# First fetch of one tile, fewer repeated products, and the last quad's projections in two banks

## The chip, the cores and the metric

The kernel runs on one core of one Trainium2 chip. The metric is the device time of one execution, in microseconds (us); the median of several executions is compared.

## The reference

The input is 64 images of 224 x 224 x 3 in float32. Each image is cut into 14 x 14 patches of 16 x 16 x 3 pixels, and each patch (768 numbers) is projected to a token of 192: `h = patches @ W + b`, 196 tokens for an image. Two residual blocks follow.

```
h = h + attn(layernorm(h))
h = h + ffn(layernorm(h))

attn: z = softmax over the 196 tokens of x @ W_A, for 12 heads
      out[i] = sum over j of z[(j - i) mod 196] / 196 * V[j],  V = x @ W_V
      result = out @ W_proj + b_proj
ffn:  Xn = X / |X|, logits = Xn @ slots (8 experts x 4 slots)
      D = softmax of logits over the tokens, C = softmax over the 32 slots
      per slot: gelu(D-weighted sum of Xn @ W_down + b) @ W_up + b
      result = C-weighted sum over the slots
```

The token mixing of `attn` is a circular correlation, so the kernel does it in the frequency domain. All of it is float32.

## The kernel before

**Tiles and quads.** The embedding works on tiles: 64 rows of patches by 2 patches make 128 tokens, 98 tiles in all. VectorE transposes a tile's pixels into `x_t` (`turn`), TensorE multiplies it by `w_tok` in six products (`embed`), each of which the trace shows as two passes, and VectorE adds the bias into `h_rows` (`rows`). Seven tiles make a group, which DMAs move to `h`, the layout by images (`move_h`). The two blocks work on quads of four images, 16 quads, numbered 0 to 15.

**The start.** The first 18 tiles are embedded ahead of the first step. Their pixels come in chunks, listed in `CHUNKS` as (group, first tile, end); each chunk has a semaphore of its own, and `turn` waits for it at its first tile. `fetch_first` issues a chunk in eight DMAs, four of them from SP and four from ScalarE's queue. ScalarE's queue also carries `w_tok`, the first of all, and `b_tok`, right behind its half of the first chunk; TensorE waits for both before its first product.

**Steps.** The engines run written-out programs that meet only by semaphores. In step s TensorE, ScalarE, VectorE and GpSimd work on the attention of quad s, the norm and the forward transform of quad s + 1, and the experts of quad s - 1. TensorE's order in a step (line 1297 on) is fixed, and up to seven tiles stand in it, at places t = 0 to 6. The 98 tiles run out in step 12. From there `keep_warm` (line 1092) repeats six products of an old tile into a bank that nobody reads, at the places that `WARM` names: t = 5 in steps 12, 13 and 14, t = 0 in steps 13, 14 and 15. At t = 0 the repeat stands between `head_coefs` and `turn_units`, at t = 5 between `expert_up` and `head_tokens`.

**The end of a step.** For image i, `inverse` leaves a spectrum in bank I, ScalarE copies the sine half (`mixed_sine`), VectorE forms sums and differences in `mix` (`mixed_sums`, lines 832 and 833), ScalarE rounds them to `mix_t_hi` (`mixed`), GpSimd takes the rest (`mixed_low`, line 491), TensorE projects (`project`, into bank J), and VectorE adds the result to h and takes its statistics (`residual`, lines 842 and 847). All four images use bank J, so `project(i)` waits for `residual(i - 1)`. For the last quad the moments of images 0 to 2 are taken after residual(2) (`moments_of`), ahead of the hidden blocks (`hidden_blocks`, line 920) and of residual(3).

**The heads of the next quad.** `turn_heads`, `head_tokens` and `turn_soft` stand at the end of a step, with a copy on ScalarE (line 580), a maximum on VectorE (line 804), an exponential on ScalarE and a scaling on VectorE between them. GpSimd's roots (`roots_of`, line 496) end the second norm of quad s; VectorE uses them in `scale_of` (line 870). GpSimd's power (`rstd`, line 458) belongs to the first norm of quad s + 1.

After step 15, `last_step` does the experts of quad 15 alone.

Of the kernel before, what the change touches and what calls it, by code (L numbers as in the profile page):

```python
# [21 lines left out]
DIM = 192  # L22
# [157 lines left out]
def build(nc, x, tok_b, pack, w_v_in, w_p_in, w_tok_in, out):  # L180
    ctx = ExitStack()
    with ctx:
# [98 lines left out]
        s_x_first = [sem(f"s_x_first{i}") for i in range(5)]  # L281
# [71 lines left out]
        CHUNKS = ((0, 0, 3), (0, 3, HT), (1, 0, 3), (1, 3, HT), (2, 0, LEAD))  # L353
# [47 lines left out]

        split = ((w_v, w_v_parts), (w_p, w_p_parts))
# [4 lines left out]
        def _(sp):  # L407
# [32 lines left out]
            fetch_first(sp, 4, (0,))  # L440
            sp.wait_ge(s_rows, HT)
# [110 lines left out]
        def _(act):  # L552
# [165 lines left out]
            for chunk in range(1, 5):  # L718
                fetch_first(act, chunk, (1,))
# [16 lines left out]
        def _(dve):  # L736
# [88 lines left out]
            def mixed_sums(k, i):  # L825

                b = k * QI + i
                dve.wait_ge(s_sine, b + 1)
                after(dve, s_mix_lo, b - 1)
                even = I[0:CH, 0:2 * TOK].rearrange("p (s c t) -> p s c t", s=2, c=2)[:, :, 0, :]  # L830
                odd = sine[i % 2][:, :, :]
                nc.vector.tensor_tensor(mix[i % 2][:, :, 0:HALF], even, odd, ALU.add)
                nc.vector.tensor_tensor(mix[i % 2][:, :, HALF:TOK][:, :, ::-1], even, odd, ALU.subtract).then_inc(s_ms, 1)

            def residual(k, i):
                b, q = k * QI + i, k % 2
                if b == 0:
                    dve.wait_ge(s_turn, FILL)
                if i == 0 and k >= 2:
# [3 lines left out]
                                        J[0:HALF, 0:2 * DIM].rearrange("p (c d) -> p c d", c=2),  # L843
# [225 lines left out]
        def _(pe):  # L1069
# [20 lines left out]
            WARM = {12: (5,), 13: (0, 5), 14: (0, 5), 15: (0,)}  # L1090
# [86 lines left out]
            def project(k, i):  # L1177
# [4 lines left out]
                after(pe, s_h1, b)  # L1182
                for c in range(2):
                    tk = slice(c * HALF, (c + 1) * HALF)
                    dst, (hi, lo), (w_hi, w_lo) = J[0:HALF, c * DIM:(c + 1) * DIM], mix_parts[i % 2], w_p_parts
                    mm_parts(dst, (hi[0:CH, 0, tk], lo[0:CH, 0, tk]), (w_hi[0:CH, 0, :], w_lo[0:CH, 0, :]), stop=False)

                    mm(dst, hi[:, 1, tk], w_hi[:, 1, :], start=False, stop=False)
                    mm(dst, hi[:, 1, tk], w_lo[:, 1, :], start=False, stop=False)
                    last = mm(dst, lo[0:CH, 1, tk], w_hi[0:CH, 1, :], start=False)  # L1190
# [92 lines left out]
            def step(s):  # L1283
# [5 lines left out]
                def tile(t):  # L1289
# [4 lines left out]
                    elif 12 <= s < QUADS and t in WARM[s]:  # L1294
                        keep_warm()
# [130 lines left out]
```

## Time and profile before

| | us |
|---|---|
| median of 3 executions | 639.32 |
| lowest and highest | 639.18, 641.9 |
| the profiled execution | 636.43 |
| its span, first to last instruction | 634.4 |
| TensorE busy in the span | 601.9 (95%) |
| VectorE, ScalarE, GpSimd busy | 466.8, 358.7, 341.7 |

The profile has a row for each instruction. Busy time of TensorE is modelled and its matmuls are pipelined, so that a busy engine is not one at its peak. The granted clock is the share of TensorE's full clock (2.4 GHz) that the chip allowed; 0.50 is the lower of its two levels. Over the whole span it is 0.989. `[0.74 <-POOL mix_t_lo L491]` at the end of a row says that the engine had been idle for 0.74 us before it, and that what ended this was GpSimd's work of line 491.

### The profile page before, as it was taken

What the parts mean: (1) busy time and instruction counts of PE and PEld (TensorE: products, weight loads), DVE (VectorE), ACT (ScalarE), POOL (GpSimd) and SP (SyncE); (2) the same over time, 40 slices, a digit from 0 to 9 for tenths busy, and PEclk for the clock granted to TensorE, in tenths of its full rate; (3) what the DMA queues carried; (4) which work ended last, traced back from release to release, by engine and by line L of the source; (5) the groups of instructions that cost most, each with busy time, mean ns of one, the idle gap of its engine ahead of it and who ended that gap; (6) DMA issues with size and microseconds to landing.
All of it is one profiled execution on the core that took longest, in us unless ns stands there. A gap on an engine that the chain in (4) does not pass through costs nothing.

```text
span 634.4 us, 16604 instructions
## 1 busy us (share of the span) xinstructions
PE 601.9 (95%) x6142; PEld 558.8 (88%) x6142; DVE 466.8 (74%) x1401; ACT 358.7 (57%) x883; POOL 341.7 (54%) x364
## 2 busy tenths in 40 slices
PE   2999999999999999999999999999999999999984
PEld 2998889899999999999998999999998998898863
DVE  1684768787877878787878878787878778695752
ACT  0022436656565665655656675655566577686562
POOL 0035656465564646556465646557465658686420
PEclk9999999999999999999999999999999999999968
DMA  9976482826437382644538247113730212110111
GB/s 252 262 197 138 92 174 43 184 60 132 97 69 151 69 176 61 134 100 96 125 68 184 58 84 163 28 28 74 153 69 11 60 20 55 24 41 2 39 37 40
DMA packets 39421, 61.08 MB, mean 96 GB/s; under 512 B 4589, under 2 KB 36270, under 8 KB 36526
## 3 DMA queue, kind: packets, MB, share of 16 engines
q1 hardware_dynamic: 34792, 53.68, 38.9%
q10 hardware_dynamic: 4550, 6.35, 3.7%
q8 instruction: 49, 0.80, 0.5%
q14 instruction: 30, 0.25, 0.1%
HBM read 40.75 MB, written 9.63 MB: 79 GB/s over the span
## 4 chain that ended last, share of the span: by engine, by line
PE 71%; POOL 9%; issue 9%; DVE 5%; ACT 2%; DMA 2%; ACTq 1%; DVEq 0%; POOLq 0%
PE bank L1071 65%; POOL mix_t_lo L491 4%; PE bank L1202 3%; POOL sumdif L466 2%; POOL sumdif L467 2%; DMA x_raw<-in_x 1%; ACT xln L561 1%; POOL u_spec L485 1%; ACTq L388 1%; DVE h_rows L933 1%; POOL sm L458 1%; DMA h<-h_rows 1%; DVE st L773 1%; PE bank L1136 1%; PE bank L1123 1%
## 5 line engine op out<-in xcount | busy, mean ns | idle before, releaser
L1071 PE MATMUL bank<-w_tok,x_t 128*128 128x192 f32 x1278 | 231.9, 333 | 13.8 <-DVE x_t L750 12.0
L1071 PEld LDWEIGHTS bank<-w_tok,x_t 128*128 128x128 f32 x1278 | 208.6, 192 | 21.2 <-DMA b_tok<-in_tok_b 12.0
L491 POOL TENSOR_TENSOR mix_t_lo<-mix,mix_t_hi 96x392 fp32r<-96x392 f32 x64 | 65.4, 1021 | 87.6 <-ACT mix_t_hi L609 87.4
L750 DVE STREAM_TRANSPOSE x_t<-x_raw 128x768 f32<-128x768 f32 x94 | 90.6, 966 | 14.1 <-DMA x_raw<-in_x 14.0
L485 POOL TENSOR_TENSOR u_spec<-v_own,v_cross 98x384 f32<-98x384 f32 x64 | 64.2, 1003 | 26.9 <-DVE v_cross L821 26.7
L496 POOL TENSOR_TENSOR sm<-sm,halves 98x16 f32<-98x16 f32 (+2 forms) x17 | 47.0, 2763 | 56.9 <-DVE sm L865 56.9
L478 POOL TENSOR_TENSOR spec_lo<-spec,spec_hi 96x392 fp32r<-96x392 f32 x64 | 64.6, 1019 | 23.5 <-DVE sm L875 22.6
L561 ACT ACTIVATE xln<-h,sm 98x192 f32<-98x192 f32 x128 | 62.6, 540 | 23.9 <-DVE sm L799 23.7
L1071 PE MATMUL bank<-w_p_hi,mix_t_hi 96*98 96x192 f32 (+1 forms) x256 | 69.9, 273 | 1.6 <-POOL mix_t_lo L491 0.7
L1071 PE MATMUL bank<-w_v_hi,spec_hi 96*98 96x192 f32 x256 | 67.8, 265 | 1.8 <-DVE v_cross L821 1.4
L762 DVE TENSOR_TENSOR h_rows<-bank,b_tok 128x192 f32<-128x192 f32 x98 | 33.9, 346 | 47.5 <-PE bank L1071 47.4
L620 ACT ACTIVATE xn<-h_rows,sm 98x192 f32<-98x192 f32 x128 | 61.2, 542 | 13.4 <-DVE sm L875 13.4
L1071 PE MATMUL bank<-w_p_hi,mix_t_lo 96*98 96x192 f32 x256 | 64.8, 253 | 0.0
L1071 PE MATMUL bank<-w_v_hi,spec_lo 96*98 96x192 f32 x256 | 64.7, 253 | 0.0
L1071 PE MATMUL bank<-w_p_lo,mix_t_hi 96*98 96x192 f32 (+1 forms) x256 | 64.5, 252 | 0.0
L1071 PE MATMUL bank<-w_v_lo,spec_hi 96*98 96x192 f32 x256 | 64.4, 252 | 0.0
L458 POOL TENSOR_TENSOR sm<-sm,neg_halves 98x8 f32<-98x8 f32 x16 | 26.4, 1647 | 67.5 <-DVE sm L794 67.5
L1071 PE MATMUL bank<-pack,u_spec 98*96 98x98 f32 x512 | 54.2, 248 | 0.0
L842 DVE TENSOR_TENSOR h_rows<-bank,h 98x384 f32<-98x384 f32 x64 | 35.2, 550 | 25.3 <-PE bank L1071 25.3
L1071 PEld LDWEIGHTS bank<-w_p_hi,mix_t_hi 96*98 96x98 f32 (+1 forms) x256 | 41.9, 164 | 12.2 <-issue 6.1
L1071 PEld LDWEIGHTS bank<-pack,u_spec 98*96 98x96 f32 x512 | 50.2, 164 | 0.9 <-issue 0.9
L1071 PE MATMUL bank<-pack,sumdif 98*96 98x98 f32 x512 | 49.1, 248 | 0.4 <-ACT spec_hi L572 0.4
(121 smaller groups left out, 1285.2 us busy)
## 6 DMA issues: line engine op xcount, KB each, us to landing
x_raw<-in_x SPq DMA_DIRECT2D x88, 336.0 KB, 8.0
out<-h_rows SPq DMA_DIRECT2D x60, 147.0 KB
h<-h_rows SPq DMA_DIRECT2D x224, 36.8 KB
x_raw<-in_x SPq DMA_DIRECT2D x16, 144.0 KB, 8.1
x_raw<-in_x SPq DMA_DIRECT2D x8, 192.0 KB, 10.8
x_raw<-in_x ACTq DMA_DIRECT2D x8, 192.0 KB, 12.6
x_raw<-in_x ACTq DMA_DIRECT2D x8, 144.0 KB, 9.7
pack<-in_pack ACTq DMA_DIRECT2D x1, 1004.0 KB
```

What stands on the lines that cost most here:

```text
L458: nc.gpsimd.tensor_tensor(sm[:, 1, :, :], sm[:, 3, :, :], neg_halves[0:HALF, :, :], ALU.pow).then_inc(s_rstd, 1)
L478: nc.gpsimd.tensor_tensor(lo[:, :, :], spec[i][:, :, :], hi[:, :, :].bitcast(F32), ALU.subtract).then_inc(s_spec_lo, 1)
L485: nc.gpsimd.tensor_tensor(u_spec[i % 2][:, :, :], v_own[i % 2][:, :, :], v_cross[i % 2][:, :, :], ALU.add).then_inc(s_u, 1)
L491: nc.gpsimd.tensor_tensor(lo[0:CH, :, :], mix[i % 2][:, :, :], hi[0:CH, :, :].bitcast(F32), ALU.subtract).then_inc(s_mix_lo, 1)
L496: nc.gpsimd.tensor_tensor(sm2[:, 5:7, :, images], sm2[:, 2:4, :, images], halves[0:HALF, :, :, images], ALU.pow).then_inc(s_root, 1)
L561: last = nc.scalar.activation(xln[i][:, c, :], h[k % 3][:, c, i, :], ACT.Identity, bias=sm[:, 4, c, i:i + 1], scale=sm[:, 1, c, i:i + 1])
L620: last = nc.scalar.activation(xn[:, i, c, :], h1[:, c, q * QI + i, :], ACT.Identity, bias=sm2[:, 4, c, i:i + 1], scale=sm2[:, 1, c, i:i + 1])
L750: nc.vector.transpose(x_t[n % XT][:, :, :, :].rearrange("p c u t -> p u c t"), src[:, :, :, at].rearrange("p u r (s x) -> p s u r x", s=2) ...
L762: nc.vector.tensor_tensor(h_rows[g % ROWBUFS][:, j, :], src[:, 0:DIM], b_tok[:, :], ALU.add).then_inc(s_rows, 1)
L842: nc.vector.tensor_tensor(h1[:, :, q * QI + i, :], J[0:HALF, 0:2 * DIM].rearrange("p (c d) -> p c d", c=2), h[k % 3][:, :, i, :], ALU.add) ...
L1071: return nc.tensor.matmul(dst, lhsT, rhs, start=start, stop=stop, **kw)
L1202: last = nc.tensor.transpose(F[i % 2][0:CH, at:at + HALF], xn[:, i, c, s * CH:(s + 1) * CH], ident[0:HALF, 0:HALF])
```

## The change

Three parts. The first chunk is cut into one of one tile and one of two, so that there are six chunks. The six repeats of `keep_warm` in steps 12 to 15 issue three products each and not six. In the last quad, projections 1 and 3 go to bank A[0] and 0 and 2 stay in J; each waits for the residual that last read its own bank (projection 1 for the coefficients, which were in A[0]), and VectorE does the fourth `mixed_sums` ahead of residual(1).

```diff
-        CHUNKS = ((0, 0, 3), (0, 3, HT), (1, 0, 3), (1, 3, HT), (2, 0, LEAD))
+        CHUNKS = ((0, 0, 1), (0, 1, 3), (0, 3, HT), (1, 0, 3), (1, 3, HT), (2, 0, LEAD))
...
+        def projected(k, i):
+
+            return A[0] if k == QUADS - 1 and i % 2 else J
...
+            fetch_first(sp, 5, (0,))
...
-            for chunk in range(1, 5):
+            for chunk in range(1, 6):
                 fetch_first(act, chunk, (1,))
...
                 nc.vector.tensor_tensor(mix[i % 2][:, :, HALF:TOK][:, :, ::-1], even, odd, ALU.subtract).then_inc(s_ms, 1)
+                if (k, i) == (QUADS - 1, QI - 1):
+
+                    summed(k, 1)
 
             def residual(k, i):
+                if (k, i) != (QUADS - 1, 1):
+                    summed(k, i)
+
+            def summed(k, i):
                 b, q = k * QI + i, k % 2
...
-                                        J[0:HALF, 0:2 * DIM].rearrange("p (c d) -> p c d", c=2),
+                                        projected(k, i)[0:HALF, 0:2 * DIM].rearrange("p (c d) -> p c d", c=2),
...
-            WARM = {12: (5,), 13: (0, 5), 14: (0, 5), 15: (0,)}
+            WARM = {12: {5: 3}, 13: {0: 3, 5: 3}, 14: {0: 3, 5: 3}, 15: {0: 3}}
...
                 pe.wait_ge(s_mix_lo, b + 1)
-                after(pe, s_h1, b)
+                if k < QUADS - 1 or i == 0:
+                    after(pe, s_h1, b)
+                elif i == 1:
+                    pe.wait_ge(s_coef, k + 1)
+                else:
+                    pe.wait_ge(s_h1, b - 1)
...
-                        keep_warm()
+                        keep_warm(WARM[s][t])
```

The order of ScalarE's DMA queue at the very start of the program, before (x_raw0 and x_raw1 are the pixels of groups 0 and 1; the tiles of group 2 go to h1_rows):

```order
L715 DMA w_tok<-in_w_tok 128x1152
L370 DMA x_raw0<-in_x 32x4x288 x4
L717 DMA b_tok<-in_tok_b 128x192
L370 DMA x_raw0<-in_x 32x4x384 x4
L370 DMA x_raw1<-in_x 32x4x288 x4
```

and with the change:

```order
L720 DMA w_tok<-in_w_tok 128x1152
L370 DMA x_raw0<-in_x 32x4x96 x4
L722 DMA b_tok<-in_tok_b 128x192
L370 DMA x_raw0<-in_x 32x4x192 x4
L370 DMA x_raw0<-in_x 32x4x384 x4
L370 DMA x_raw1<-in_x 32x4x288 x4
```

The tiles of index 1 and 2 have moved behind b_tok, in pieces of 192 floats; the first chunk has pieces of 96 floats. SP's queue changes in the same way, without w_tok and b_tok.

TensorE in step 14 at place t = 5, before (zh and zh_t are the head scores of the next quad, hid_blk the experts' hidden values, w_tok and x_t0 the repeat):

```order
L1123 MATMUL bank2<-pack,zh 98x128 x2
L1071 MATMUL bank7<-pack,hid_blk 128x192 x2
L1071 MATMUL bank0<-w_tok,x_t0 128x192 x6
L1071 MATMUL bank1<-pack,zh_t 128x196 x2
L1071 MATMUL bank3<-y,c_t 98x192
```

and with the change:

```order
L1135 MATMUL bank2<-pack,zh 98x128 x2
L1083 MATMUL bank7<-pack,hid_blk 128x192 x2
L1083 MATMUL bank0<-w_tok,x_t0 128x192 x3
L1083 MATMUL bank1<-pack,zh_t 128x196 x2
L1083 MATMUL bank3<-y,c_t 98x192
```

Only the count of the repeat differs.

VectorE in step 15, from the scaling of the combine weights to residual(2), before (bank5 is J, bank1 is A[0], mix1 holds the sums of images 1 and 3):

```order
L911 TENSOR_TENSOR c_n<-c_s,c_m 98x256
L916 TENSOR_SCALAR xs<-bank7,d_m 128x192
L842 TENSOR_TENSOR h1_rows<-bank5,h0 98x2x192
L847 BN_STATS st2<-h1_rows 98x6 x2
L832 TENSOR_TENSOR mix1<-bank4,sine1 96x2x98
L833 TENSOR_TENSOR mix1<-bank4,sine1 96x2x98
L842 TENSOR_TENSOR h1_rows<-bank5,h0 98x2x192
L847 BN_STATS st2<-h1_rows 98x6 x2
```

and with the change:

```order
L923 TENSOR_TENSOR c_n<-c_s,c_m 98x256
L928 TENSOR_SCALAR xs<-bank7,d_m 128x192
L837 TENSOR_TENSOR mix1<-bank4,sine1 96x2x98
L838 TENSOR_TENSOR mix1<-bank4,sine1 96x2x98
L854 TENSOR_TENSOR h1_rows<-bank1,h0 98x2x192
L859 BN_STATS st2<-h1_rows 98x6 x2
L854 TENSOR_TENSOR h1_rows<-bank5,h0 98x2x192
L859 BN_STATS st2<-h1_rows 98x6 x2
```

The sums of image 3 have moved ahead of residual(1), and residual(1) reads bank1.

## Rows read from the trace of the kernel before

**Rows 1.** Page, chain that ended last, shares of the span by engine

```profile
PE 71%; POOL 9%; issue 9%; DVE 5%; ACT 2%; DMA 2%; ACTq 1%; DVEq 0%; POOLq 0%
```

**Rows 2.** Timeline, VectorE at the start: start us, duration us, instructions, idle before

```profile
10.92 2.70 DVE L750 STREAM_TRANSPOSE x_t<-x_raw 128x768 f32<-128x768 f32 x3 [10.92 <-DMA x_raw<-in_x]
...
16.81 0.98 DVE L750 STREAM_TRANSPOSE x_t<-x_raw 128x768 f32<-128x768 f32 x1 [0.32 <-DMA x_raw<-in_x]
...
20.02 0.36 DVE L762 TENSOR_TENSOR h_rows<-bank,b_tok 128x192 f32<-128x192 f32 x1 [0.71 <-PE bank L1071]
```

**Rows 3.** Windows (engines' busy us, PEclk, DMA share, GB/s); DMA issues, 0 to 40

```profile
3.00:28.00 25.00, 15.96 (x87) 15.99 (x88) 10.42 (x16) 1.49 (x2) 0.00 (x0) 1.00 1.08 297
32.00:36.00 4.00, 4.00 (x27) 4.00 (x26) 3.59 (x10) 0.00 (x0) 0.00 (x0) 1.00 0.39 90
...
w_tok<-in_w_tok ACTq DMA_DIRECT2D x1, 576.0 KB, 5.1
...
b_tok<-in_tok_b ACTq DMA_DIRECT2D x1, 96.0 KB, 8.4
```

**Rows 4.** Chain of waits at the start: start us, length us, what

```profile
28.22 1.41 ACTq L388
```

**Rows 5.** Timeline, TensorE in step 14, 543 to 563

```profile
550.16 2.11 PE L1071 MATMUL bank<-w_tok,x_t 128*128 128x192 f32 x12
552.11 0.83 PE L1071 MATMUL bank<-pack,zh_t 98*128 98x196 f32 x4
...
557.18 2.18 PE L1071 MATMUL bank<-w_tok,x_t 128*128 128x192 f32 x12
```

**Rows 6.** Timelines of ScalarE, VectorE and GpSimd in step 14, 543 to 563

```profile
549.44 0.37 ACT L580 COPY zh_t<-bank 98x256 f32<-98x256 f32 x1 [0.78 <-PE bank L1123]
...
552.98 0.36 DVE L804 TENSOR_REDUCE z_m<-bank 128x1 f32<-128x196 f32 x1 [1.31 <-PE bank L1071]
...
555.76 0.15 DVE L870 SCALAR_TENSOR_TENSOR sm<-sm 98x8 f32<-98x8 f32 x1
...
561.15 0.56 DVE L821 TENSOR_TENSOR v_own<-bank,coef 98x384 f32<-98x384 f32 x1 [0.36 <-PE bank L1071]
...
551.75 2.91 POOL L496 TENSOR_TENSOR sm<-sm,halves 98x16 f32<-98x16 f32 x1 [2.96 <-DVE sm L865]
...
560.86 1.65 POOL L458 TENSOR_TENSOR sm<-sm,neg_halves 98x8 f32<-98x8 f32 x1 [0.95 <-DVE sm L794]
```

**Rows 7.** Timeline, VectorE at the second image's products in step 15

```profile
590.27 0.56 DVE L821 TENSOR_TENSOR v_own<-bank,coef 98x384 f32<-98x384 f32 x1 [2.32 <-PE bank L1071]
```

**Rows 8.** Timelines of VectorE and TensorE at the end of step 15

```profile
600.87 0.54 DVE L842 TENSOR_TENSOR h_rows<-bank,h 98x384 f32<-98x384 f32 x1
...
601.98 0.34 DVE L832 TENSOR_TENSOR mix<-bank,sine 96x196 f32<-96x196 f32 x1
...
603.65 0.56 DVE L842 TENSOR_TENSOR h_rows<-bank,h 98x384 f32<-98x384 f32 x1 [1.07 <-PE bank L1071]
...
606.63 0.55 DVE L842 TENSOR_TENSOR h_rows<-bank,h 98x384 f32<-98x384 f32 x1
...
604.36 0.30 PE L1071 MATMUL bank<-w_p_hi,mix_t_hi 96*98 96x192 f32 x1 [0.74 <-POOL mix_t_lo L491]
```

**Rows 9.** Windows of TensorE (busy us, granted clock, DMA) and its timeline for expert_up

```profile
551.00:554.50 3.50, 2.78 (x28) 1.00 0.02 5
...
604.00:606.00 2.00, 1.29 (x12) 1.00 0.00 0
606.00:608.00 2.00, 1.23 (x4) 0.58 0.00 0
...
616.00:618.00 2.00, 2.00 (x22) 0.86 0.45 133
...
549.40 0.92 PE L1071 MATMUL bank<-pack,hid_blk 128*128 128x192 f32 x4
606.77 1.65 PE L1071 MATMUL bank<-pack,hid_blk 128*128 128x192 f32 x4 [1.12 <-DVE hid_blk L923]
```

More of the change, by code:

```diff
@@ L280, in build @@
         s_parts = sem("s_parts")
-        s_x_first = [sem(f"s_x_first{i}") for i in range(5)]
+        s_x_first = [sem(f"s_x_first{i}") for i in range(6)]
         s_x = [sem(f"s_x{i}") for i in range(2)]
@@ L1181, in project @@
                 pe.wait_ge(s_mix_lo, b + 1)
-                after(pe, s_h1, b)
+                if k < QUADS - 1 or i == 0:
[4 more added lines that the diff above has]
+                    pe.wait_ge(s_h1, b - 1)
                 for c in range(2):
                     tk = slice(c * HALF, (c + 1) * HALF)
-                    dst, (hi, lo), (w_hi, w_lo) = J[0:HALF, c * DIM:(c + 1) * DIM], mix_parts[i % 2], w_p_parts
+                    dst = projected(k, i)[0:HALF, c * DIM:(c + 1) * DIM]
+                    (hi, lo), (w_hi, w_lo) = mix_parts[i % 2], w_p_parts
                     mm_parts(dst, (hi[0:CH, 0, tk], lo[0:CH, 0, tk]), (w_hi[0:CH, 0, :], w_lo[0:CH, 0, :]), stop=False)
```

## The prediction

> **What bounds the kernel now.** I read the chain of work that ended last first. TensorE carries 71% of it, GpSimd, VectorE and issue most of the rest [rows 1]: a microsecond taken from TensorE counts where TensorE is what the others wait for, and nowhere else. Then I went to the three places that the change touches, with the timelines by engine, since a chain shows only what ended last.
>
> *The start.* VectorE's first transpose waits for the first chunk until 10.92 us; that chunk holds three tiles. The fourth tile waits for its own chunk too, until 16.81, and the third tile's row is read out of its bank at 20.02, so that TensorE begins the fourth tile at about 20.0 [rows 2]. The DMA engines are saturated meanwhile (share 1.08, 297 GB/s) [rows 3]. What follows hangs on the seventh tile's row: the moves of h are issued from 28.22 on, one behind the other [rows 4], and then the statistics, the queue of SP and the first step. None of that is tied to an absolute time, so an earlier embedding moves all of it.
>
> *The steps without tiles.* In quad step 14 TensorE repeats six products at 550.16 (1.95 us to the next row) and again at 557.18 [rows 5]. The first repeat stands between `turn_heads` and `head_tokens`. ScalarE has zh_t copied by 549.81, VectorE has idled 1.31 us before it takes the maximum at 552.98, and GpSimd's roots, begun at 551.75, end at 554.66, 1.10 us before VectorE uses them at 555.76 [rows 5, 6]. So the first repeat lies on the path with just over 1 us of room behind it. The second repeat ends in front of `turn_units` and `values(1)`; VectorE waits 0.36 us for the latter (561.15), but GpSimd's power for the next quad runs from 560.86 to 562.51, whatever TensorE does [rows 6]. So that repeat is mostly covered.
>
> *The last step.* The same second repeat has no such power beside it: VectorE has waited 2.32 us for TensorE at 590.27 [rows 7]. At the end VectorE does residual(1) at 600.87, the fourth sums at 601.98, waits 1.07 us for project(2), does residual(2) at 603.65 and, without a pause of its own, residual(3) at 606.63. TensorE has waited 0.74 us for mix_lo at 604.36 [rows 8]. From there TensorE is at the lower of its two clock levels: the granted clock reads 0.58 for 606 to 608 and 0.86 for 616 to 618, which puts the fall near 606.3 and the rise near 616.6 [rows 9].
>
> **The change, part by part.** *The chunk of one tile.* Two thirds of the first chunk, 786 KB of 1180, no longer stand ahead of the first transpose: at 297 GB/s that is 2.65 us. b_tok, which the first product also waits for, is issued behind the chunk on ScalarE's queue and landed 8.4 us after its issue; it moves with it. But the fourth tile's chunk has the same bytes ahead of it as before. It lands at 16.81, 0.98 us of transpose and 0.1 of wait later TensorE can start at 17.9 instead of 20.0 [rows 2, 3]. So the gain is cut to 2.1 us. Against it stands the price of smaller pieces: rows of 384 and 768 bytes where 1152 stood. No row shows such loads from HBM. The nearest is the moves of h in pieces of 768 bytes, 90 GB/s at a share of 0.39, which is 231 GB/s at full share where the loads have 275 [rows 3]: 16% slower, 0.5 us on the 786 KB of the second chunk, and at twice that rate of loss 0.5 us on the 393 KB of the first, together 1.0 us. The other end is nothing. I take the middle, 0.5 us, and with it a gain of **1.6 us**. As bounds I keep 2.1 gained and, if each of the 1024 added pieces cost as much as one of 1152 bytes (4.0 us in all at 297 GB/s), 1.9 us lost. The four further issues on SP and ScalarE cost nothing: SP is idle behind them until the seventh row, ScalarE until the table copy and the moves; if they did show, it would be as late moves at 28.22.
>
> The Trainium skill, in "DMA: Bandwidth & Descriptors", section Specifications, asks for at least 512 bytes per transfer for line rate. Read as a doubled price for the first chunk alone, its rule would make the gate 1.3 us later and the sum 0.8 us smaller than mine. No run so far shows which holds.
>
> *The repeats.* Six places lose three products each. From the row, three cost 0.97 us of the 1.95. The three places in front of `head_tokens` (steps 12, 13, 14) lie on the path: 3 x 0.97 = **2.9 us**. What is late next is the roots, 0.1 us behind. The two in front of `turn_units` in steps 13 and 14 shorten TensorE by the same, but GpSimd's power gives at most the 0.2 to 0.5 us that `values(1)` and the later waits contribute: I take 0.4 each, **0.8 us**, bounds 0 and 1.9. The one in step 15 gives 0.97 less what ScalarE's units then hold back (turn_units(1) comes to wait for its xn): **0.6 us**, bounds 0.2 and 0.97.
>
> *The last quad.* The fourth sums go ahead of residual(1), and the odd projections go to bank A[0], which is idle once the coefficients are copied; without that TensorE would have to wait for residual(1) before project(2). The added wait on the coefficients costs nothing: VectorE's products at 590.27, long before, already used them [rows 7]. Nor do the new waits on s_h1, each one residual further back than before. VectorE does the fourth sums 1.1 us earlier, ScalarE's copy gains 0.8 (it queues behind xs_t), and project(3) closes up to project(2) at about 603.6 instead of 604.36. But VectorE's path goes through project(2) at 603.65, the moments, the hidden blocks and only then residual(3) at 606.63, long after project(3) has ended either way [rows 8]. So this part is worth **0**; the cover is VectorE's own work from 603.65 to 606.63. Bounds: 0.8 gained (all of the earlier copy), 0.3 lost (if the sums now wait for the fourth sine, which ends just ahead of them).
>
> **Sum:** 1.6 + 2.9 + 0.8 + 0.6 + 0 = 5.9 us. The profiled execution took 636.43 us, its span 634.4; the median of the runs is 639.32, 2.9 above it. A change like this should show in all of them alike, so I set it against both: profiled 630.5, median **633.4 us**.
>
> **The clock.** The rows show why this can go wrong. The repeats do no work; what they do is keep TensorE busy. Before the fall at 606.3 TensorE had been busy 1.29 us of 2 (604 to 606), with no single gap over 1.2 us; in step 14 it is busy 2.78 of 3.5 us in the thinnest stretch that I found, and the clock held [rows 9]. With 1 us less in each repeat the gaps do not grow, since most of that time disappears. So I expect the full clock to hold up to the last step.
>
> The Trainium skill, "TensorE: Matmul & The Clock Gate", section Why this matters for your kernels, ties a fall to one long idle gap between bursts. By that rule nothing here could fall and this rival would be void; the rows at 606.3 differ, so it is kept.
>
> **Rivals.** (1) *The clock falls in a step without tiles.* Place: behind `combine`, where TensorE waits for z_n. Price: a low stretch lasts 10.2 us as in the tail, where `expert_up` takes 1.65 us against 0.92 [rows 9]; 10.2 us at half rate are 5.1 us of lost work, and with the little slack there 4.5 us. For it: lower activity, in four steps. Against: 79% busy against 65%. One fall gives 639.3 - 5.9 + 4.5 = 637.9; two give 642.4 and three 646.9, slower than before: it decides from the second fall on.
> (2) *The repeats were covered.* If ScalarE's exponential or the roots end no earlier, steps 12 to 14 give nothing: only 1.6 + 0.6 remain, 637.1. For it: the roots have only 0.1 us of room left. Against: they hang on work that moves too.
> (3) *The start gains nothing,* because small pieces or b_tok hold it: 5.9 - 1.6 = 4.3, so 635.0.
> The rule of the Trainium skill on 512 bytes ("DMA: Bandwidth & Descriptors", Specifications) would land between this and the forecast, at 634.2; its chance is in the 0.10 given to rival (3).
> (4) *The low stretch of the tail does not come or is shorter.* The gaps there move by some microseconds. `expert_up` alone would gain 0.73 us, and 10.2 us at half rate hold 5.1 at most; TensorE is not on the path all that time, so I take 3.5 us: 629.9. For it: idle time is merged, not added. Against: its amount stays.
>
> **How the numbers follow.** Forecast 0.58; rival (1) with one fall 0.07, with two or more 0.05; (2) 0.11; (3) 0.10; (4) 0.07; 0.02 for a loss from the small pieces. A measurement of this kernel can tell about 0.5%, 3.2 us, from no change, so faster means under 636.1. Faster: 0.55 of the forecast, 0.08 of (3), 0.07 of (4), 0.70. Same: 0.03 + 0.02 + 0.11 + 0.07, 0.23. Slower: 0.05 + 0.02, 0.07. The forecast's own range is 631 to 636; the wider one runs from 629.5 (rival 4) to 638.5 (rivals 1 and 2), and leaves out two falls.
>
> **What the profile would show.** Start: first transpose near 8.5 us, a wait of some tenths to 1 us for the fourth tile's chunk at 16.8 to 17.3, moves of h issued at 26.6. If that wait ends after 18, the pieces are dear. Steps: step 14's period down by 1.4 us, six passes where twelve stood, and hardly any time between the end of the roots and VectorE's use of them. Last step: project(3) directly behind project(2), residual(2) still waiting for project(2), and TensorE's idle time in one piece of 2 us before `expert_up`. The prediction is wrong if the granted clock is below 1.00 before the last step, if the steps keep their period, or if the time before `expert_up` shrinks more than the steps ahead of it give.

## The result, and the profile after

| | before | after |
|---|---|---|
| median of 20 executions each, us | 638.66 | 635.67 |
| lowest to highest, us | 635.64 to 642.03 | 633.25 to 639.17 |
| the profiled execution, us | 636.43 | 636.28 |
| its span, us | 634.4 | 634.5 |
| mean granted clock in it | 0.989 | 0.986 |

The ratio of after to before is 0.9965, 95% interval 0.995 to 0.998: 2.2 us faster (1.3 to 3.2), where 5.9 were forecast. The forecast of 633.4 was taken from a median of 639.32 over three executions; over twenty it is 638.66, so that the time comes out nearer to the forecast than the gain does. The two profiled executions differ by only 0.15 us, less than the medians; so the profile is read place by place and not by its end.

**Chain that ended last, shares of the span by engine:**

```profile
PE 69%; POOL 10%; issue 9%; DVE 6%; ACT 2%; DMA 2%; ACTq 2%; DVEq 0%; POOLq 0%
```

TensorE had 71% [rows 1]; GpSimd and VectorE have a point more each.

**The start.** VectorE's timeline, then TensorE's:

```profile
7.75 0.98 DVE L755 STREAM_TRANSPOSE x_t<-x_raw 128x768 f32<-128x768 f32 x1 [7.75 <-DMA x_raw<-in_x]
13.39 1.84 DVE L755 STREAM_TRANSPOSE x_t<-x_raw 128x768 f32<-128x768 f32 x2 [4.66 <-DMA x_raw<-in_x]
...
18.15 0.98 DVE L755 STREAM_TRANSPOSE x_t<-x_raw 128x768 f32<-128x768 f32 x1 [2.67 <-DMA x_raw<-in_x]
...
20.76 0.36 DVE L767 TENSOR_TENSOR h_rows<-bank,b_tok 128x192 f32<-128x192 f32 x1 [0.51 <-PE bank L1083]
```

```profile
9.62 4.21 PE L1083 MATMUL bank<-w_tok,x_t 128*128 128x192 f32 x12 [9.62 <-DMA b_tok<-in_tok_b]
14.43 7.76 PE L1083 MATMUL bank<-w_tok,x_t 128*128 128x192 f32 x33 [0.60 <-DVE x_t L755]
```

The first transpose comes 3.2 us earlier, but the fourth tile's chunk lands at 18.15 and not at 16.81, and the third tile's row is read 0.74 later [rows 2]. TensorE waits for b_tok until 9.62, takes 4.21 us for the twelve passes of its first tile, twice what it takes later, pauses for 0.60 and goes on at that pace. From 14.43 on it has no wait, so in this execution the late fourth chunk did not hold it: the slow passes did. Windows of TensorE count the passes of each microsecond (in brackets; the next column is the granted clock, the last two DMA's share and GB/s). After:

```profile
15.00:16.00 1.00, 1.00 (x5) 1.00 1.09 288
16.00:17.00 1.00, 1.00 (x5) 1.00 1.07 295
...
18.00:19.00 1.00, 1.00 (x5) 1.00 1.07 286
19.00:20.00 1.00, 1.00 (x8) 1.00 1.09 308
```

and before:

```profile
15.00:16.00 1.00, 1.00 (x5) 1.00 1.09 257
16.00:17.00 1.00, 1.00 (x8) 1.00 1.09 325
```

Five passes at first, eight from 16 us on before and from 19 us on after. The granted clock reads 1.00 throughout, so its column does not show this half pace. That 1.00 is no measurement: the trace's own clock records begin at 15.8 us before and at 18.8 after, in both with one at the full level, and where there is no record the column shows 1.00. The half pace ends where the first record begins; that it is the lower clock level is a likely reading and not shown.

**Steps 13 and 14.** A step ends with the maximum of the next quad's heads. The one at 553.91 ends step 13, and what follows is step 14; so in [rows 5, 6] the repeat at 550.16 is place t = 5 of step 13, and the one at 557.18 place t = 0 of step 14. VectorE, then GpSimd:

```profile
553.91 0.36 DVE L809 TENSOR_REDUCE z_m<-bank 128x1 f32<-128x196 f32 x1 [0.33 <-PE bank L1083]
...
556.69 0.91 DVE L882 SCALAR_TENSOR_TENSOR sm<-sm 98x8 f32<-98x8 f32 x1
```

```profile
553.66 2.91 POOL L501 TENSOR_TENSOR sm<-sm,halves 98x16 f32<-98x16 f32 x1 [2.97 <-DVE sm L877]
556.54 1.04 POOL L483 TENSOR_TENSOR spec_lo<-spec,spec_hi 96x392 fp32r<-96x392 f32 x1
```

The wait ahead of the maximum fell from 1.31 to 0.33 us [rows 6], as expected. But the scaling, 0.15 us before [rows 6], takes 0.91: it begins inside GpSimd's spec_lo and ends with it, at 557.6. The same stands behind the repeats of steps 12 and 14 (585.52, 0.91 us, for the latter); for step 12:

```profile
528.12 0.91 DVE L882 SCALAR_TENSOR_TENSOR sm<-sm 98x8 f32<-98x8 f32 x1
```

In the kernel before, GpSimd's spec_lo had ended just ahead of the scaling at 555.76:

```profile
554.63 1.03 POOL L478 TENSOR_TENSOR spec_lo<-spec,spec_hi 96x392 fp32r<-96x392 f32 x1
```

The clock also fell in step 14; windows of TensorE:

```profile
557.00:559.00 2.00, 2.00 (x19) 0.77 0.00 0
559.00:561.00 2.00, 2.00 (x11) 0.50 0.15 36
561.00:563.00 2.00, 2.00 (x22) 0.87 0.43 115
```

Shares below 1.00 that add up to 3.4 us at the lower level. A fall of the same length stands at 73 to 77, in step 0. There TensorE had waited 1.62 us for VectorE's products (1.35 before), and from the first maximum, 55.74, to the second, 91.44, it is 35.70 us where the kernel before has 33.93. This 1.8 us, with 0.6 at the start, is why the profiled execution shows no gain.

**The last step.** VectorE, then TensorE:

```profile
590.75 0.56 DVE L826 TENSOR_TENSOR v_own<-bank,coef 98x384 f32<-98x384 f32 x1 [1.53 <-PE bank L1083]
...
601.43 0.34 DVE L837 TENSOR_TENSOR mix<-bank,sine 96x196 f32<-96x196 f32 x1
...
604.22 0.56 DVE L854 TENSOR_TENSOR h_rows<-bank,h 98x384 f32<-98x384 f32 x1 [1.06 <-PE bank L1083]
...
607.20 0.55 DVE L854 TENSOR_TENSOR h_rows<-bank,h 98x384 f32<-98x384 f32 x1
```

```profile
607.34 0.92 PE L1083 MATMUL bank<-pack,hid_blk 128*128 128x192 f32 x4 [2.05 <-DVE hid_blk L935]
```

From the products of the second image to residual(2) it is 13.47 us, 13.38 before [rows 7, 8]; residual(2) waits for project(2) as before, and TensorE's idle time ahead of `expert_up` stands in one piece of 2.05. `expert_up` itself ran at full clock, 0.92 us against 1.65 [rows 9], because the fall came later:

```profile
606.00:608.00 2.00, 0.66 (x4) 1.00 0.00 0
608.00:610.00 2.00, 1.32 (x18) 0.82 0.00 0
610.00:612.00 2.00, 0.47 (x3) 0.50 0.01 4
```

So of the 0.57 us by which residual(2) is later than before [rows 8], all but 0.1 is made up by the final output.

### The profile page after: what moved, and what is told of

The parts are those of the page before. It is cut to its first block, busy times and chain, and to the rows that moved or that the text cites. A ratio compares the mean times of both kernels' runs of the same rounds, so it can differ in the third digit from the quotient of the medians.

```text
span 634.5 us, 16540 instructions
## 1 busy us (share of the span) xinstructions
PE 601.1 (95%) x6106; PEld 556.9 (88%) x6106; DVE 468.8 (74%) x1401; ACT 358.0 (56%) x883; POOL 341.9 (54%) x364
## 4 chain that ended last, share of the span: by engine, by line
PE 69%; POOL 10%; issue 9%; DVE 6%; ACT 2%; DMA 2%; ACTq 2%; DVEq 0%; POOLq 0%
PE bank L1083 63%; POOL mix_t_lo L496 4%; PE bank L1220 3%; POOL sumdif L471 2%; POOL sumdif L472 2%; DMA x_raw<-in_x 1%; DVE h_rows L945 1%; ACT xln L566 1%; ACTq L388 1%; POOL u_spec L490 1%; POOL sm L463 1%; DVE st L778 1%; DMA h<-h_rows 1%; PE bank L1135 1%; ACT xn L625 1%
```

## The experiments

Every kernel was timed in five rounds against the kernel before; the ratio is to that. The maximum z_m stands once in a step, so its distance is the step's period (a step's own repeat at t = 5 counts in it, the scaling behind that repeat in the next). Before, it was 33.92 in step 12 and 29.10 and 29.11 in steps 13 and 14; with the change 32.95, 28.57 and 28.83 (the last with the fall).

### The parts alone

`e1_chunk_only` has only the new `CHUNKS`, `e2_repeats_only` only `WARM`, `e3_quad_only` only the last quad; `e4_repeats_quad` is the change with the old `CHUNKS`. The repeats write to a bank that nobody reads, so in no experiment is a part of the output left out.

> Only the first chunk is cut in two (tile 0, then tiles 1 and 2); six repeated products and one bank for the last quad's projections stay. Theory A (the small pieces cost more than the early first tile gives): about 0.6 us slower than the kernel before, with tile 0's transpose at about 7.8 us, the fourth tile's chunk landing at about 18.1 and the maximum of the step ahead of the first at about 55.7 (before 55.18). Rival B (my prediction's term): 1.6 us faster, with that maximum at about 53.6. Rival C: nothing, because a later wait on the moves of h or on the tables absorbs either sign; then the maximum stays at 55.2.

> Only the six repeats are cut from six to three products. Theory A (the places t = 5 gain only what lies ahead of the end of GpSimd's spec_lo, t = 0 next to nothing): about 2.5 us faster, 0.97 of it in step 12, 0.5 in step 13, 0.3 in step 14, 0.2 in step 15, and the scaling in front of the second norm again lasting some 0.9 us instead of 0.15 in steps 13 and 14. Rival B (my prediction's terms): 4.3 us faster. Rival C (fewer products let the clock fall in a step without tiles): a stretch at half clock in steps 12 to 14 which costs about what the products give, so within 1 us of the kernel before.

> Only the last quad: odd projections into bank A[0] and the fourth sums ahead of residual(1). Theory A: nothing up to residual(2), which waits for project(2) either way; 0 to 0.3 us. Rival B: the earlier fourth sums shorten TensorE's idle gap before expert_up so that the stretch at half clock in the tail starts later or is shorter; then up to 2 us faster, to be seen as the granted clock of 606 to 617 being above the kernel before's.

> The change without the cut of the first chunk. Theory A: the sum of the two parts, 2.5 to 3 us faster than the kernel before and 0.6 us faster than the whole change. Rival B (my prediction's terms): 4.3 us faster, and 1.6 us slower than the whole change. Rival C (parts interact through the clock): differs from the sum of the two single parts by over 1 us.

| | median us | before us | ratio, 95% interval |
|---|---|---|---|
| e1, cut of the first chunk | 636.69 | 637.81 | 0.9986 (0.9964 to 1.0007) |
| e2, repeats | 634.95 | 637.81 | 0.9955 (0.9934 to 0.9977) |
| e3, last quad | 636.9 | 637.81 | 0.9995 (0.9972 to 1.0017) |
| e4, repeats and last quad | 634.65 | 637.81 | 0.9942 (0.9919 to 0.9964) |

The repeats bring the gain; the other two can't be told from nothing. The change, which has the cut as well, stands at 0.9965 and e4 at 0.9942; these intervals overlap.

Part of the repeats' gain goes with the clock. The mean granted clock is 0.989 in e2, 0.990 in e4 and 0.986 in the kernel before. Among the executions with a clock of 0.988 to 0.991 the medians are 636.3 before (27 of 111), 634.9 in e2 (9 of 12) and 634.6 in e4 (6 of 6): at like clock the repeats bring about 1.4 to 1.7 us of the 2.9 to 3.2. That is an estimate from few executions.

e2, VectorE in steps 12 to 15:

```profile
489.84 0.36 DVE L804 TENSOR_REDUCE z_m<-bank 128x1 f32<-128x196 f32 x1 [0.18 <-PE bank L1071]
...
522.79 0.36 DVE L804 TENSOR_REDUCE z_m<-bank 128x1 f32<-128x196 f32 x1 [0.33 <-PE bank L1071]
...
551.36 0.36 DVE L804 TENSOR_REDUCE z_m<-bank 128x1 f32<-128x196 f32 x1 [0.33 <-PE bank L1071]
...
554.14 0.91 DVE L870 SCALAR_TENSOR_TENSOR sm<-sm 98x8 f32<-98x8 f32 x1
...
579.94 0.36 DVE L804 TENSOR_REDUCE z_m<-bank 128x1 f32<-128x196 f32 x1 [0.33 <-PE bank L1071]
```

Periods of 32.95, 28.57 and 28.58: 0.97, 0.53 and 0.53 less. In step 15 the products of the second image follow the maximum by 7.99 us and not by 8.18, 0.19 less, but only 0.09 of it is left at residual(2), 21.47 us behind the maximum and not 21.56. The sum is 2.1 us. In e3 the way from those products to residual(2) is 13.39 us against 13.38: nothing. Its rival, a shorter fall in the tail, stands in its profile (607.2 to 614.0, 6.8 us and not 10.2) but not in its time.

e1 refutes my theory A as to the size. Its start in VectorE's and TensorE's timelines:

```profile
17.81 0.98 DVE L751 STREAM_TRANSPOSE x_t<-x_raw 128x768 f32<-128x768 f32 x1 [2.55 <-DMA x_raw<-in_x]
...
27.19 0.36 DVE L763 TENSOR_TENSOR h_rows<-bank,b_tok 128x192 f32<-128x192 f32 x1 [0.71 <-PE bank L1072]
```

```profile
9.10 4.21 PE L1072 MATMUL bank<-w_tok,x_t 128*128 128x192 f32 x12 [9.10 <-DMA b_tok<-in_tok_b]
14.21 4.17 PE L1072 MATMUL bank<-w_tok,x_t 128*128 128x192 f32 x24 [0.91 <-DVE x_t L751]
19.08 9.21 PE L1072 MATMUL bank<-w_tok,x_t 128*128 128x192 f32 x55 [0.70 <-DVE h_rows L763]
```

Here a longer pause (0.91 us) was followed by full pace (24 passes in 4.17 us), and TensorE then waited 0.70 us behind the fourth tile's chunk. The seventh tile's row is read at 27.19, 0.63 earlier than in the kernel before, where the change had it at 28.56, 0.74 later.

### The place t = 0

```diff
-            WARM = {12: {5: 3}, 13: {0: 3, 5: 3}, 14: {0: 3, 5: 3}, 15: {0: 3}}
+            WARM = {12: {5: 3}, 13: {0: 6, 5: 3}, 14: {0: 6, 5: 3}, 15: {0: 6}}
```

> The repeats and the last quad, but only the places t = 5 are cut to three products; the places t = 0 of steps 13, 14 and 15 keep six. Theory A (the places t = 0 in steps 13 and 14 are covered by GpSimd's power for the next quad, and VectorE's collision takes the rest): periods of 28.6 in steps 13 and 14 as with both cut, and 0.2 us lost in step 15; within 0.3 us of the kernel with all six cut. Rival B (my prediction's 0.4 for each of the two places): periods of about 29.0 in steps 13 and 14, 0.8 us slower than with all cut.

635.01 us against 638.32, ratio 0.9954 (0.9939 to 0.997), the same as with all six cut. VectorE:

```profile
524.30 0.36 DVE L808 TENSOR_REDUCE z_m<-bank 128x1 f32<-128x196 f32 x1 [0.34 <-PE bank L1082]
...
552.89 0.36 DVE L808 TENSOR_REDUCE z_m<-bank 128x1 f32<-128x196 f32 x1 [0.33 <-PE bank L1082]
...
581.49 0.36 DVE L808 TENSOR_REDUCE z_m<-bank 128x1 f32<-128x196 f32 x1 [0.33 <-PE bank L1082]
```

28.59 and 28.60: the places t = 0 of steps 13 and 14 are worth nothing. Rival B, my own term of 0.4 for each, is out.

### The collision behind the roots

GpSimd's order at the end of a step; the rest as in e4:

```diff
                 on(spectra_low, s + 1, 0)
-                on(roots, s)
                 on(spectra_low, s + 1, 1)
+                on(roots, s)
```

> The repeats and the last quad as in the change, one fetch of three tiles as before, and GpSimd's second spec_lo of the next quad moved ahead of the roots. Theory A (VectorE's scaling in front of the second norm waits out the spec_lo that runs behind the roots): with that spec_lo gone, the scaling lasts 0.15 us again, the periods of steps 13 and 14 fall from 28.57 to about 28.1 (towards the 1.37 us for each that I predicted) if the roots themselves come early enough; about 0.8 us faster than without the reorder. Rival B (the roots are the bound): they now start behind 1.0 us more of spec_lo, and the periods stay at 28.5 or grow towards 29. Rival C (the spec_lo costs nothing to VectorE; the 0.9 us row is a wait for something else): the row stays at 0.9 us.

640.43 us against 638.32, ratio 1.003 (1.001 to 1.0049): slower. GpSimd, then VectorE in step 14:

```profile
558.44 2.91 POOL L500 TENSOR_TENSOR sm<-sm,halves 98x16 f32<-98x16 f32 x1 [2.75 <-DVE sm L876]
```

```profile
558.70 0.36 DVE L808 TENSOR_REDUCE z_m<-bank 128x1 f32<-128x196 f32 x1 [0.33 <-PE bank L1082]
...
561.47 0.16 DVE L881 SCALAR_TENSOR_TENSOR sm<-sm 98x8 f32<-98x8 f32 x1
...
587.33 0.36 DVE L808 TENSOR_REDUCE z_m<-bank 128x1 f32<-128x196 f32 x1 [0.33 <-PE bank L1082]
```

The scaling lasts 0.16 us again, so the 0.91 us were indeed GpSimd's spec_lo beside it. The Trainium skill, "GPSIMD Engine Reference", section 1 (Specifications), says that GpSimd shares its SBUF interfaces with VectorE, with contention where an instruction of VectorE has two SBUF inputs, as this one has. These rows agree.

The period is 28.65 and 28.63, no shorter than with the collision. Yet that does not settle theory A, since the reorder made a second collision. In e4 the chain of waits runs from the scaling (0.84 us of it) through the products, GpSimd's u_spec, the power, sumdif and mix_lo to project(3). In e5 that chain is gone. The spec_lo pair now runs from 553.66 to 555.69, beside VectorE's `hid_blk`, whose two instructions take 1.28 us where e4 has 0.49, and TensorE waits for them ahead of `expert_up`:

```profile
554.77 1.28 DVE L934 TENSOR_TENSOR hid_blk<-hid,pack 128x128 f32<-128x128 f32 x2
```

```profile
556.10 0.92 PE L1082 MATMUL bank<-pack,hid_blk 128*128 128x192 f32 x4 [0.79 <-DVE hid_blk L934]
```

In e4 TensorE has no wait there. Without these 0.79 us the period would be about 27.9, an estimate close to the 27.7 that the prediction's terms give (29.1 less 1.37); no run here shows a step free of both collisions, so whether another bound holds the period at 28.6 stays open. In steps 5 to 11, which have tiles, the period is 36.67 against 35.93. VectorE's hid_blk lasts 1.27 us there too, and a wait of 0.78 or 0.79 us stands ahead of each `expert_up`: that makes the kernel slower, and not the roots of rival B, which stand nowhere in the chain of waits of steps 5 to 11.

### No repeats

```diff
+            WARM = {12: {}, 13: {}, 14: {}, 15: {}}
```

> As the version with the repeats and the last quad changed, but steps 12 to 15 issue no repeated product at all. Theory A (the path of steps 13 and 14 now lies on GpSimd's and ScalarE's chains, so TensorE's time is no longer the price, and the repeats only hold the clock): the periods of steps 13 and 14 stay at about 28.6 at full clock, but TensorE's pauses grow and the granted clock falls in one or more of these steps, 1.7 us for each fall; the mean clock of its runs under 0.987 and 1 to 3 us slower than with three products. Rival B (the clock does not need the repeats): mean clock 0.989, periods 28.6, and the same time or up to 1 us faster. Rival C (my prediction's 0.97 us for each three products goes on): periods of about 28.0, 2 us faster.

645.28 us against 637.55, ratio 1.013 (1.0079 to 1.0181). TensorE's windows (busy, granted clock, DMA):

```profile
520.00:540.00 20.00, 17.87 (x149) 0.74 0.19 46
...
560.00:580.00 20.00, 19.31 (x144) 0.58 0.12 32
580.00:600.00 20.00, 17.14 (x189) 0.85 0.10 28
```

Step 12 has 32.50 us, step 13 30.98 and step 14 35.69: theory A, and far beyond the 1 to 3 us that I gave it. The mean granted clock of its executions is 0.964. That of the kernel before is 0.986 (111 executions), of e2 and e8, with three products, 0.989 each, of the change 0.988. So no run shows that the cut from six to three lets the clock fall: six products have such falls too (the profile of e10, below, has one in each of steps 13, 14 and 15; the other four with six have none), and of ten profiles with three at t = 5, three have one (the change, e12 and e16). Why six should have the lower mean clock stays open.

### The half pace at the start

20 products of a tile of ones ahead of the first tile, in the kernel before (`ones` is a tile that GpSimd fills at the start):

```diff
+            pe.wait_ge(s_ones, 1)
+            for k in range(20):
+                mm(HB[:, 0:DIM], ones[:, 0:128], ones[:, :])
             pe.wait_ge(s_embed, N_FIRST)
```

`e11_chunk_warm` has the cut as well, with 13 ahead of the first tile and 5 between the first and the second.

> The kernel before, with 20 products of a tile of ones issued by TensorE ahead of its first tile, into the bank that the first tile overwrites; nothing else changes. Theory A (TensorE's first products of a kernel run at half pace, three to four passes in 0.5 us of the trace up to 16 us, and five from then on, whatever operand they have): the first tile now takes 2.0 us and not 4.1, and everything behind it comes 1.8 to 2.1 us earlier, the maximum of the first heads at about 53; 2 us faster. Rival B (the first tile is slow because of its weights or its operands, which arrive while DMA is saturated): the first tile takes 4.1 us again and nothing is gained. Rival C (the fourth tile's chunk becomes the bound): a gain of 1 us at most, with a wait for that chunk ending at about 17.

> The first chunk cut in two as in the change, six repeats and one bank; 13 products of a tile of ones ahead of the first tile and 5 between the first and the second, so that TensorE has no long pause at the start. Theory A (the cut itself makes the fourth tile's chunk land at about 18 instead of 17, which then is the bound): the start gains 0.9 us on the kernel before and comes out about 1 us behind the kernel that only has the products of ones. Rival B (the small pieces cost nothing): as early as the kernel with the products of ones alone, or earlier. If theory A of the half pace is wrong, it comes out as the kernel with only the cut.

e10: 637.37 us against 638.32, ratio 0.9989 (0.996 to 1.0018). e11: 639.04, ratio 1.0026 (1.0006 to 1.0047). e10, TensorE's timeline, then three of its windows:

```profile
1.05 9.62 PE L1074 MATMUL bank<-ones 128*128 128x192 f32 x40 [1.05 <-POOL ones L533]
12.40 6.09 PE L1074 MATMUL bank<-w_tok,x_t 128*128 128x192 f32 x36 [1.73 <-DMA b_tok<-in_tok_b]
```

```profile
13.00:14.00 1.00, 1.00 (x8) 1.00 1.09 244
...
72.00:74.00 2.00, 2.00 (x12) 0.50 0.11 18
74.00:76.00 2.00, 2.00 (x10) 0.72 0.33 50
```

Three tiles now take 6.09 us where the first alone took 4.1: the half pace belongs to TensorE's first microseconds of work, whatever it multiplies, and rival B is out. The Trainium skill, "TensorE: Matmul & The Clock Gate", section Part 1, says that the array starts a kernel at half rate and that the number of slow matmuls varies from execution to execution. The rows agree with both, as paces: full pace came at about 16 us in the kernel before, 17 in e3, 14 in e1 and 19 in the change.

The seventh row is read at 26.75 (e10) and 26.71 (e11), 1.1 us before the 27.82 of the kernel before, and the first maximum comes at 54.0 and 53.2 against 55.2. Yet neither kernel is faster, and e11 is 1.7 us slower, beyond its interval. In step 0 VectorE waits for a load of pixels until 69.42 in e10 (69.88 before), its products of the fourth image stand behind that transpose, and TensorE waits 2.10 us for them (1.35 before). e10's clock fell there, at 72 to 75 (the windows above); e11 had no fall there in its profile, but a mean clock of 0.984 over its executions (0.985 before, in the same rounds); where it lost the time is not shown.

### The pause in step 0, and the pause of the cut

`e13_step0_only` is e4 with 4 products of ones ahead of the fourth image's values in step 0; `e12_warm_step0` is e13 with the 20 ahead of the first tile. `e14_after_filled` is the whole change with 5 between the first and the second tile; `e16_cut_warm_step0` the whole change with 13, 5 and 4.

```diff
                 on(project, s, 0)
+                if s == 0:
+                    for k in range(4):
+                        mm(F[0][:, 0:DIM], ones[:, 0:128], ones[:, :])
                 on(values, s, 3)
```

> The repeats and the last quad, one fetch of three tiles, 20 products of ones ahead of the first tile, and 4 more in step 0 ahead of the fourth image's values, where TensorE waits for VectorE behind a load of pixels. Theory A (the warmed start gives 1.2 to 1.8 us; the load in step 0 takes back half of it and the longer pause there lets the clock fall; filling the pause holds the clock): maximum of the first heads at 53 to 54, no fall of the granted clock between 60 and 80 us, and 0.7 to 1.0 us faster than without these products, 3.5 to 4.5 us faster than the kernel before, which would beat both kernels. Rival B (the load takes all of it): no faster than the version without. Rival C (the fall in step 0 does not depend on the pause): a stretch of 3.4 us at half clock there in spite of the products.

> The same without the products ahead of the first tile: only the 4 in step 0. Theory A (the pause in step 0 is where executions of these kernels lose some of their clock): the mean granted clock rises by 0.001 to 0.002 over the version without, the time falls by 0.5 to 1 us. Rival B (the falls lie elsewhere): no change.

> The whole change, with 5 products of ones between TensorE's first and second tile, so that the pause which the cut of the first chunk opens there is filled. Theory A (that pause, at 13.8 to 14.4 us, is what kept TensorE at half pace until 18.9 us in the changed kernel, where one with the same cut was at full pace at 14.2): full pace from 13 to 14 us on, the seventh tile's row at about 27.2 and not 28.56, the maximum of the first heads at about 54.9 and not 55.74; 0.3 to 0.8 us faster than the change. Rival B (the half pace of the second tile has another cause, its operands or its chunk): half pace until 18 again.

> The whole change with products of ones: 13 ahead of the first tile, 5 between the first and the second, 4 in step 0 ahead of the fourth image's values. Against the version that has such products and one fetch of three tiles (ratio 0.9934 to the kernel before) it differs only by the cut of the first chunk, with TensorE's half pace out of the comparison. Theory A (the cut makes the fourth tile's chunk land 0.8 us later, and with a warm TensorE that chunk is the bound): the seventh tile's row at 27.0 to 27.5 and the time 0 to 0.8 us slower than without the cut. Rival B (the cut is free): the seventh row at 26.7 to 26.9, the same ratio. Rival C (the early first tile is worth something by itself): 1 us faster than without the cut.

| | median us | before us | ratio, 95% interval |
|---|---|---|---|
| e12, warm start, step 0 filled | 633.75 | 637.55 | 0.9934 (0.991 to 0.9958) |
| e13, step 0 filled | 634.49 | 637.55 | 0.9952 (0.9931 to 0.9973) |
| e14, the change, pause filled | 635.86 | 637.55 | 0.9965 (0.9939 to 0.9991) |
| e16, the change, warm, both filled | 633.92 | 637.94 | 0.9951 (0.9932 to 0.997) |

e12 in step 0, VectorE's wait, then TensorE:

```profile
68.83 0.98 DVE L757 STREAM_TRANSPOSE x_t<-x_raw 128x768 f32<-128x768 f32 x1 [3.30 <-DMA x_raw<-in_x]
```

```profile
68.74 1.49 PE L1085 MATMUL bank<-ones 128*128 128x192 f32 x8
70.86 0.30 PE L1085 MATMUL bank<-w_v_hi,spec_hi 96*98 96x192 f32 x1 [0.63 <-DVE v_cross L828]
```

The first maximum comes at 53.55 and the next at 88.06, 1.05 us ahead of the kernel before, with the full clock between 60 and 80 us. e12 has the lowest median of all: 0.7 us below e13, and its ratio is below the change's, though both intervals overlap with its own. e13 alone does nothing against e4 (0.9942): the falls that cost most lie elsewhere, or are too rare to show.

e14 answers its question by the pace: twelve passes of the first tile in 4.17 us, then full pace from 15 us on (four passes in the microsecond before, seven in that one), and the seventh row 9.38 us behind the fourth tile's landing, as in e1, where the change needed 10.41. So where the half pace goes on, it costs 1.0 us. That the pause prolongs it is not shown: each is one execution, and e1 had full pace behind an unfilled pause. The rest of what I expected did not come, since the fourth chunk itself landed at 19.08 in that execution, and in step 0 TensorE waited 3.00 us and the clock fell for 6.8. The time is that of the change.

e16 against e12 leaves the cut (and 13 and 5 products of ones where e12 has 20): fourth chunk 17.65 against 17.55, seventh row 27.03 against 26.93, ratio 0.9951 against 0.9934. With a warm TensorE the cut brings nothing. In all three pairs that differ by it (the change and e4, e11 and e10, e16 and e12) the ratio is 0.0017 to 0.0037 higher with the cut, in e1 it is 0.0014 lower; whether it costs 1 us the intervals don't tell. Rival C is out.

### Another cut

```diff
-        CHUNKS = ((0, 0, 3), (0, 3, HT), (1, 0, 3), (1, 3, HT), (2, 0, LEAD))
+        CHUNKS = ((0, 0, 2), (0, 2, HT), (1, 0, 3), (1, 3, HT), (2, 0, LEAD))
```

> The repeats and the last quad as in the change; the first chunk of three tiles is cut after its second tile and not after its first (pieces of 768 and 384 bytes). Theory A (what the early fetch gives is TensorE's half pace begun earlier; what the pieces take is a later fourth chunk): first transpose at about 9.3 us, fourth chunk at 17.3 to 18.2, the seventh row at 27.5 to 28.5 where the uncut kernels have 27.8 to 29.1: within 0.5 us of the uncut version (ratio 0.995). Rival B (pieces under 512 bytes are what is dear): here only the third tile has them, so the fourth chunk lands no later than in the uncut kernels, at about 17.2, and the seventh row comes 1 us earlier, at 27.

The expectation misdescribes this kernel: the third tile is fetched with the four behind it, in pieces of 1920 bytes, so none of 384 are there. 635.59 us against 637.94, ratio 0.9962 (0.9942 to 0.9981). Transpose at 10.52, the next chunk at 17.43, the seventh row at 28.76. It says nothing on the price of small pieces, only that two tiles first are no better than three.

## Why the prediction was wrong

The direction held; 3.7 of the 5.9 us were not there. The steps that failed are the term for the start, which came to nothing, and the room behind the repeats at t = 5 and t = 0.

**The start (1.6 predicted, about 0 found).** Two links failed. First, I had the fourth chunk land where it was, at 16.8 to 17.3, with 0.5 us for small pieces. It landed at 18.15 in the change, and at 17.33, 17.65, 17.81 and 19.08 in the other kernels with the cut, mean 18.0. In the eight kernels without it where VectorE waited for that landing it came at 16.81 to 17.64, mean 17.3. The difference is 0.7, between my middle and the 1.0 that I had as the dear end. The two ranges overlap, though, and the pairs e11 and e10 (17.33, 17.36) and e16 and e12 (17.65, 17.55) show next to none. The 512-byte rule that I quoted from the Trainium skill, "DMA: Bandwidth & Descriptors", Specifications, came to 1.3 us by my own reading of it as a doubled price, an estimate; the packets under 512 bytes in the first 40 us did rise from 878 to 2008, but the delay was half of that or less.
Second, I took "TensorE starts the fourth tile at 20.0" as the effect of a late first chunk. It was the half pace of TensorE's first tile, 4.1 us for what takes 1.95 later; an earlier first tile moves that half pace forward, and in the change it lasted 9.2 us and not 4. Over all profiled executions the seventh row was read at 27.82 to 29.13 without the cut (eight kernels, mean 28.5) and at 27.19, 28.46 and 28.56 with it (mean 28.1). So the cut brought 0.4 us there and not 1.6. The kernel before, on whose rows alone I argued, was the earliest of its eight. And "none of that is tied to an absolute time" overlooked the load in step 0, where e11 lost 0.9 of the 2.0 us by which its first maximum was earlier, and e10, whose clock fell, all of its 1.2.

**The place t = 5 (2.9 predicted).** Each repeat gave its 0.97 us at the maximum behind it (VectorE's wait fell from 1.31 to 0.33). What failed is the 1.10 us of room behind that: I had the roots 0.1 us behind, but not the spec_lo that GpSimd runs directly behind them, from 554.63 to 555.66 in the kernel before. VectorE's scaling stood 0.1 us behind its end. Moved forward it meets spec_lo, lasts 0.91 us and not 0.15, and its end gains 0.2 us of the 0.97. This is so behind the repeat of step 12 as well; its period shows the whole 0.97 only because it ends ahead of the scaling. Together with t = 0, steps 13 and 14 gave 0.53 each, and step 15 0.09. The chain of waits in e4 goes through the longer scaling, and e5, where it is short again, made the same collision at hid_blk. So the collision is shown; that it is all of what is missing here is not.

**The place t = 0 (0.8 and 0.6 predicted).** Covered in steps 13 and 14, as my lower bound had it: 0 (e8, in steps that have the collision). In step 15 the products of the second image come 0.15 us sooner behind the maximum in e4 than in e8 (8.01 and 8.16), under the 0.2 to 0.97 that I gave; what holds the rest is not shown.

**The last quad (0 predicted).** 0 found, by e3 (within 1.5 us) and by residual(2), which still waits 1.06 us for project(2).

**The rivals.** (1) The clock did fall in step 14, once, and made 0.53 us into 0.28; six products have such falls too, so it is not shown to be an effect of the change. The longest pause of TensorE in the 7 us ahead of that fall was 0.72 us, so the one-long-gap rule that I quoted is not what these rows show. (2) held in part: t = 0 covered, and about half of the gain of t = 5 taken back behind the maximum. (3) held. I had priced the two one at a time, 637.1 and 635.0, and given nothing to both at once, though they have no cause in common; the measured time lies between the two. (4) The tail's fall came 3.0 us later and was shorter in the change's profile (609.3 to 616.1 against 606.3 to 616.6); residual(2) was 0.57 us late and the end 0.1, so the tail gave back about 0.5 us; in the other kernels it stands anywhere between 604 and 622.

## What to carry to other kernels

Before a gain is put on a path, list everything that the second engine has queued directly behind the row that "ends in time", not only that row: here spec_lo ended 0.1 us ahead of a row that seemed to have 1.1 us of room. And when such an instruction is moved, look at what it now runs beside: e5 cured one collision and made another, which cost 0.79 us in each of steps 5 to 14. A start that waits for DMA differs by over 1 us between executions, so a term of 1.6 us can't rest on the rows of one. And where several terms each lean on an untested cover, two of them failing at once is a case of its own.

## What was not expected of the hardware

- TensorE's first microseconds run at half pace (five passes of a 128x128 by 128x192 product per microsecond, then eight) while the column of the granted clock reads 1.00, for want of a record. Full pace came about 4 us after the first product in the kernel before and 9.2 us after it in the change, which paused for 0.60 us in between; in e1, with a pause of 0.91, it came after 4.4.
- A VectorE instruction of 8 elements by 98 partitions takes 0.15 us alone and 0.91 beside a GpSimd TENSOR_TENSOR of 96x392; it ends when that ends. The two hid_blk instructions, 0.49 us together, take 1.28 beside the same.
- Taking all six products out of each of the six places lowered the mean granted clock from 0.986 to 0.964 and cost 7.7 us; taking out half of them cost no clock.
